# The stage ahead of attention in another order, with two buffers for turned rows, and VectorE in ScalarE's place for a copy in attention

**Profile.** How to read it: one execution, slowest core, us unless ns; L and a number is a source line. 1 busy time by engine, 2 the same in 40 slices (tenths; PEclk the granted TensorE clock), 3 DMA queues, 4 the chain that set the end, 5 groups by cost and what they waited for, 6 DMA issues and landing times. The chain is left out here.

```text
span 1810.3 us, 36724 instructions
## 1 busy us (share of the span) xinstructions
PE 1463.5 (81%) x12848; PEld 869.6 (48%) x12848; DVE 1166.5 (64%) x2742; ACT 716.1 (40%) x1073; POOL 429.5 (24%) x733
## 2 busy tenths in 40 slices
PE   4876999999999477489989989979955666398797
PEld 3443566666666233223333333333314553297597
DVE  3897455555554588587767767767708984565467
ACT  2221222222221243546556556656653332514414
POOL 1454000000000233411322322222222332516401
PEclk8898899999999788869999989999977786699899
DMA  4100000000000133331111121120012213611203
GB/s 124 28 0 1 1 0 0 0 0 0 0 0 1 55 108 119 111 56 20 25 33 19 21 37 19 19 37 2 2 44 81 83 39 100 143 50 50 48 4 49
DMA packets 91956, 69.29 MB, mean 38 GB/s; under 512 B 50081, under 2 KB 72481, under 8 KB 91553
## 3 DMA queue, kind: packets, MB, share of 16 engines
q1 hardware_dynamic: 90992, 66.75, 15.1%
q10 hardware_dynamic: 816, 0.59, 0.1%
HBM read 43.79 MB, written 23.13 MB: 37 GB/s over the span
## 5 line engine op out<-in xcount | busy, mean ns | idle before, releaser
L1142 DVE TENSOR_REDUCE MP<-PS 128x1 f32<-128x512 f32 (+3 forms) x768 | 383.5, 550 | 144.1 <-PE PS L1286 93.0
L1259 ACT ACTIVATE PT<-PS 128x1024 f32<-128x1024 f32 (+3 forms) x384 | 291.6, 812 | 166.7 <-PE PS L1332 166.2
L1282 PE MATMUL PS<-KS,QS 96*128 96x512 bf16 (+3 forms) x768 | 241.0, 348 | 46.8 <-DMA KS<-qk_parts 22.6
L1332 PE MATMUL PS<-QS,KS 99*128 99x512 bf16 (+3 forms) x768 | 192.0, 334 | 20.5 <-ACT PT L1259 10.1
L1215 POOL TENSOR_SCALAR_AFFINE_SELECT PT<-PT 128x256 f32<-128x256 f32 x256 | 102.1, 407 | 401.1 <-ACT PT L1259 399.3
L680 DVE TENSOR_TENSOR HH<-PS,SG 128x1024 f32<-128x1024 f32 x72 | 88.2, 1224 | 146.5 <-PE PS L774 135.6
L1282 PEld LDWEIGHTS PS<-KS,QS 96*128 96x128 bf16 x768 | 72.1, 99 | 226.6 <-DVE MP L1142 121.7
L728 ACT ACTIVATE SG<-PS 128x1024 f32<-128x1024 f32 x72 | 72.9, 1023 | 254.8 <-PE PS L768 254.7
L1309 PE MATMUL PS<-PT,VG 128*32 128x512 f32 (+3 forms) x1536 | 166.5, 506 | 5.6 <-POOL PT L1215 4.9
L757 PEld LDWEIGHTS PS<-WD,HH 128*128 128x128 f32 x1152 | 138.7, 192 | 30.6 <-issue 30.6
L774 PE MATMUL PS<-HT,WU 128*128 128x512 f32 x288 | 137.3, 599 | 10.7 <-DVE HH L680 10.7
(11 more groups left out here) (277 smaller groups left out, 2439.7 us busy)
## 6 DMA issues: line engine op xcount, KB each, us to landing
future_v<-VF SPq DMA_DIRECT2D x8, 1024.0 KB, 4.4
VF<-future_v SPq DMA_DIRECT2D x8, 1024.0 KB
qk_parts<-PARTS SPq DMA_DIRECT2D x24, 256.0 KB, 2.6
QS<-qk_parts SPq DMA_DIRECT2D x96, 64.0 KB
KS<-qk_parts SPq DMA_DIRECT2D x96, 64.0 KB
XR<-ht_mid SPq DMA_DIRECT2D x8, 512.0 KB, 19.5
h<-H SPq DMA_DIRECT2D x8, 256.0 KB, 2.4
H<-h SPq DMA_DIRECT2D x8, 256.0 KB
```

The lines of the kernel that those rows point to most:

```text
L1142: nc.vector.reduce_max(c.MP[:, t, half, h:h + 1], c.PS[:, max_bank(u), 0:w], X_AXIS).then_inc(max_taken, 1)
L1259: nc.scalar.activation(c.PT[:, u % 2, p, :, 0:w], c.PS[:, 2 * p:2 * p + 2, 0:w], ACT.Exp).then_inc(exp_done, 1)
L1282: last = nc.tensor.matmul(c.PS[:, bank, 0:w], c.QS[0:KM, slot, h, t * P:(t + 1) * P], c.KS[0:KM, slot, h, 512 * half:512 * half + w], star ...
L1332: mm = nc.tensor.matmul(c.PS[:, h, 0:w], c.KS[0:KA, g, h, s * P:(s + 1) * P], c.QS[0:KA, g, h, first:first + w], start=True, stop=True)
```

**Starting point.**

| what | value |
|---|---|
| time, median of 3 runs | 1814.21 us (1810.04 to 1818.56) |
| the profiled execution | 1812.12 us, its span 1810.3 us |
| PE busy | 1463.5 us, 81% of the span |
| DVE busy | 1166.5 us, 64% |
| ACT busy | 716.1 us, 40% |
| POOL busy | 429.5 us, 24% |
| granted TensorE clock, mean | 0.905 of full speed |
| stretch 603 to 760 us (`attention_inputs`) | PE 108.17, DVE 117.35, ACT 63.14, POOL 49.56 us busy; clock 0.89 |
| stretch 890 to 1020 us (inside `attention`) | PE 118.05, DVE 94.33, ACT 76.09, POOL 33.68 us busy of 130; clock 0.97 |

**Task.**

```python
h = _layernorm(x, axis=-1) * (1 + ca) + sa
x = x + ga * _L1_attn_ref(h, ...)
...
def _L1_attn_ref(x, W_qkvf, W_conv, W_proj, W_ff1, W_ff2, ln1_g, ln1_b, ln2_g, ln2_b):
    N_HEAD, FUTURE_DIM = 16, 4
    x = x + _future_attn_head(_layernorm(x, ln1_g, ln1_b), W_qkvf, W_conv, W_proj)
    h = _layernorm(x, ln2_g, ln2_b)
    x = x + jax.nn.gelu(h @ W_ff1, approximate=False) @ W_ff2
    return x
...
def _future_attn_head(h, W_qkvf, W_conv, W_proj):
    qkvf = h @ W_qkvf.T                       # q, k, v, f, 16 heads of 8
    attn = jnp.einsum('bhtd,bhsd->bhts', q, k) * hs ** (-0.5)
    ...
    up_future = jnp.einsum('bhtc,cdf->btfhd', f, W_conv).reshape(B, T, F, D)
    k_future = jnp.einsum('btfc,dc->btfd', up_future, W_qkvf[D:2 * D])
    future_attention = jnp.einsum('bhtd,bhtfd->bhtf', q, k_future)
    ...
    sm = jax.nn.softmax(full_attn, axis=-1)   # causal scores beside 4 future ones
    ...
    causal_x = jnp.einsum('bhts,bhsd->bhtd', sm_causal, v)
    new_x = (causal_x + future_x).transpose(0, 2, 1, 3).reshape(B, T, D)
    return new_x @ W_proj.T
```

**Modification.** In `attention_inputs` the loops over chunks are written out (no loop instruction), with semaphores counted from zero, and the order is another one. DVE puts the pieces of the next chunk's norms between the four products of a chunk, and a chunk's last product and its logits come after the next chunk's normed rows. PE turns the next chunk's rows between the third and the fourth batch, into banks 1 and 2, and makes its queries and keys right after the fourth; ACT takes the query and key products in two pieces between the batches. The turned rows (ZB) and the future values (VF) have two buffers each; the second norm has its own moments (MVH, VEH, RSTDH). GpSimd keeps v, then makes the third part, between the powers of the first and of the second norm. The maximum over the future logits is one instruction for four batches. `h_stats` and `normed`, not shown, are to H and O what `x_stats` and the first half of `modulated` are to X and XN. In `attention`, the turned sums are copied to ND by DVE in one instruction, placed between its maxima, where ACT made four; and DVE reduces the next group's first two maxima ahead of its copy of the shift.

```diff
--- before.py
+++ after.py
...
+            store_h(0)
+            for i in range(NC):
+                if i + 1 < NC:
+                    store_h(i + 1)
+                sp.wait_ge(s["qk_out"], i + 1)
+                sp.dma_start(scratch.qk[:, 0:8, i * P:(i + 1) * P], c.PARTS[:, 0:8, :]).then_inc(part_stored[0], 16)
+                sp.wait_ge(s["vf_out"], tok(i, B - 1))
+                sp.dma_start(scratch.vf[:, i, :, :].rearrange("b p n -> p b n"), c.VF[:, i % 2, :, :]
+                             ).then_inc(vf_stored[i % 2], 16)
+                sp.wait_ge(s["part2"], i + 1)
+                sp.dma_start(scratch.qk[:, 8:16, i * P:(i + 1) * P], c.PARTS[:, 8:16, :]
+                             ).then_inc(part_stored[1], 16)
+                sp.wait_ge(s["part3"], i + 1)
+                sp.dma_start(scratch.qk[:, 16:24, i * P:(i + 1) * P], c.PARTS[:, 16:24, :]
+                             ).then_inc(part_stored[2], 16)
...
+            def x_stats(i):
+                if i:
+                    dve.wait_ge(s["h_moments"], nth(i - 1, 1))
+                for h, _, batches in HALF_BATCHES:
+                    for b in batches:
+                        ins = nc.vector.bn_stats(c.ST[:, b, :], X4[:, b, i, :])
+                    ins.then_inc(s["x_stats"], 1)
+                if i:
+                    dve.wait_ge(s["x_normed"], nth(i - 1, 1))
+                for h, _, batches in HALF_BATCHES:
+                    dve.wait_ge(s["x_stats"], nth(i, h))
+                    for b in batches:
+                        ins = nc.vector.bn_aggr(c.MV[:, b, :], c.ST[:, b, :])
+                    ins.then_inc(s["x_moments"], 1)
+            def modulated(i):
+                for h, half, batches in HALF_BATCHES:
+                    dve.wait_ge(s["x_rstd"], nth(i, h))
+                    if i:
+                        dve.wait_ge(s["scaled"], nth(i - 1, h))
+                    for b in batches:
+                        ins = nc.vector.tensor_scalar(c.XN[:, b, :], X4[:, b, i, :], c.MV[:, b, 0:1],
+                                                      c.RSTD[:, b:b + 1], ALU.subtract, ALU.mult)
+                    ins.then_inc(s["x_normed"], 1)
                 for h, half, _ in HALF_BATCHES:
...
+                    dve.wait_ge(s["x_normed"], nth(i, h))
+                    if i:
+                        dve.wait_ge(s["h_done"], nth(i - 1, h))
                     nc.vector.tensor_tensor(c.Y[:, half, :], c.XN[:, half, :], c.MROW[:, 1, half, SCALE_A, :],
...
+                                            ALU.mult).then_inc(s["scaled"], 1)
+                if i:
+                    dve.wait_ge(s["h_stored"], 16 * i)
+                    dve.wait_ge(s["h_normed"], nth(i - 1, 1))
                 for h, half, _ in HALF_BATCHES:
...
+                    dve.wait_ge(s["scaled"], nth(i, h))
                     nc.vector.tensor_tensor(c.H[:, half, :], c.Y[:, half, :], c.MROW[:, 1, half, SHIFT_A, :],
...
+                                            ALU.add).then_inc(s["h_done"], 1)
...
+            def product(i, b):
+                dve.wait_ge(s["tok_mm"], tok(i, b))
+                dve.wait_ge(s["qv_out"], tok(i, b))
+                if i:
+                    dve.wait_ge(s["logit"], i)
+                nc.vector.tensor_tensor(c.FP[:, b, :, :], c.PS[:, BANKS[b % 2][1], :].rearrange(
+                    "p (f n) -> p f n", f=NF), bcast(c.QV[:, b, 0:D].unsqueeze(1), [P, NF, D]), ALU.mult
+                    ).then_inc(s["prod"], 1)
...
-            with dve.Fori(0, NC - 1) as i:
-                front(i + 1)
+                                  ).then_inc(s["big_out"], 1)
+            for i in range(NC):
+                if i:
+                    product(i - 1, 3)
+                    if i + 1 < NC:
+                        x_stats(i + 1)
+                    logits(i - 1)
+                product(i, 0)
+                if i + 1 < NC:
+                    modulated(i + 1)
+                product(i, 1)
+                if i + 1 < NC:
+                    h_stats(i + 1)
                 rest(i)
-                products(i, (0, 1))
-                norm(i + 1)
-                products(i, (2, 3))
-                logits(i)
-            rest(NC - 1)
-            products(NC - 1, range(B))
+                product(i, 2)
+                if i + 1 < NC:
+                    normed(i + 1)
+            product(NC - 1, 3)
             logits(NC - 1)
...
-            ln_rstd(nc, pool, c, lx, 0)
-            ln_rstd(nc, pool, c, lh, 0)
-            with pool.Fori(0, NC - 1) as i:
-                ln_rstd(nc, pool, c, lx, i + 1)
-                ln_rstd(nc, pool, c, lh, i + 1)
-                third_part(i)
+                                        ).then_inc(s["part3"], 1)
+            rstd(0, "x", c.MV, c.VE, c.RSTD)
+            rstd(0, "h", c.MVH, c.VEH, c.RSTDH)
+            for i in range(NC):
+                if i + 1 < NC:
+                    rstd(i + 1, "x", c.MV, c.VE, c.RSTD)
+                if i:
+                    keep_v(i - 1)
+                    third_part(i - 1)
+                if i + 1 < NC:
+                    rstd(i + 1, "h", c.MVH, c.VEH, c.RSTDH)
+            keep_v(NC - 1)
             third_part(NC - 1)
...
+            def normal(i):
                 for h, half, _ in HALF_BATCHES:
...
+                    act.wait_ge(s["turned"], nth(i, h))
+                    if i >= 2:
+                        act.wait_ge(s["tok_mm"], tok(i - 2, B - 1))
+                    nc.scalar.activation(c.ZB[:, i % 2, h * 256:h * 256 + 256], c.PS[:, 1 + h, 0:256], ACT.Identity,
+                                         scale=c.LNG[:, 0:1], bias=c.LNG[:, 1:2]).then_inc(s["z_ready"], 1)
+            def first_part(i, n):
+                act.wait_ge(s["qk_mm"], i + 1)
+                if i:
+                    act.wait_ge(part_stored[0], 16 * i)
+                    act.wait_ge(s["part3"], i)
+                scale = (HS ** -0.5, 1.0)[n]
+                nc.scalar.mul(c.QKF[:, 4 * n:4 * n + 4, :].rearrange("p b t -> p (b t)"), c.PS[:, 1 + n, :], scale)
+                last = nc.scalar.mul(c.PARTS[:, 4 * n:4 * n + 4, :].rearrange("p b t -> p (b t)"), c.PS[:, 1 + n, :],
+                                     scale)
+                if n:
+                    last.then_inc(s["qk_out"], 1)
+            def token(i, b):
+                act.wait_ge(s["tok_mm"], tok(i, b))
+                if i:
+                    act.wait_ge(s["v_kept"], i)
+                    act.wait_ge(s["prod"], tok(i - 1, b))
+                if i >= 2:
+                    act.wait_ge(vf_stored[i % 2], 16 * (i // 2))
+                nc.scalar.copy(c.QV[:, b, :], c.PS[:, BANKS[b % 2][0], 0:2 * D]).then_inc(s["qv_out"], 1)
+                nc.scalar.copy(c.VF[:, i % 2, b, :], c.PS[:, BANKS[b % 2][2], :]).then_inc(s["vf_out"], 1)
+            def second_part(i):
+                act.wait_ge(s["rest"], i + 1)
+                if i:
+                    act.wait_ge(part_stored[1], 16 * i)
+                nc.scalar.copy(c.PARTS[:, 8:16, :], c.QKF[:, :, :]).then_inc(s["part2"], 1)
+            act.wait_ge(s["loaded"], 16 * len(loads))
+            normal(0)
+            for i in range(NC):
+                token(i, 0)
+                first_part(i, 0)
+                token(i, 1)
+                first_part(i, 1)
+                token(i, 2)
+                if i + 1 < NC:
+                    normal(i + 1)
+                token(i, 3)
+                second_part(i)
...
+            def turn(i):
+                if i:
+                    pe.wait_ge(s["qk_out"], i)
+                for h, _, batches in HALF_BATCHES:
+                    pe.wait_ge(s["h_normed"], nth(i, h))
+                    turn_half(nc, c, 1 + h, 0, c.O, batches).then_inc(s["turned"], 1)
+            def query_key(i):
+                pe.wait_ge(s["z_ready"], nth(i, 1))
+                for n in range(2):
+                    last = nc.tensor.matmul(c.PS[:, 1 + n, :], c.WT[:, n * D:(n + 1) * D], c.ZB[:, i % 2, :],
+                                            start=True, stop=True)
+                last.then_inc(s["qk_mm"], 1)
+            def token(i, b):
+                bank = BANKS[b % 2]
+                n = tok(i, b) - 2
+                if n >= 1:
+                    pe.wait_ge(s["vf_out"], n)
+                    pe.wait_ge(s["prod"], n)
+                zb = c.ZB[:, i % 2, b * P:(b + 1) * P]
+                nc.tensor.matmul(c.PS[:, bank[0], 0:D], zb, c.WT[:, 0:D], start=True, stop=True)
+                nc.tensor.matmul(c.PS[:, bank[0], D:2 * D], zb, c.WT[:, 2 * D:3 * D], start=True, stop=True)
+                nc.tensor.matmul(c.PS[:, bank[1], :], zb, c.BIG[:, :, 0:D], start=True, stop=True)
+                nc.tensor.matmul(c.PS[:, bank[2], :], zb, c.BIG[:, :, D:2 * D], start=True, stop=True
+                                 ).then_inc(s["tok_mm"], 1)
...
+            last.then_inc(s["big_mm"], 1)
+            pe.wait_ge(s["big_out"], 1)
+            turn(0)
+            query_key(0)
```

(145 more changed lines are left out.)

88 lines of the change are left out of this document (30 added, 58 removed).

**Predicted.** The prediction took DVE to set the pace in the first stage and PE to bound attention. From 1814 us it took 4 us for the first stage and 10 us for attention: 1800 us, range 1784 to 1815 us.

**Effect.** The kernel now needs 1.5% less time.

| kernel | median | range, runs | ratio to before, 95% interval |
|---|---|---|---|
| before, measured beside it | 1815.41 us | 1810.04 to 1818.56, 4 | |
| after | 1787.1 us | 1786.67 to 1791.93, 4 | 0.9853 [0.9823, 0.9883] |

The kernel is 1.5% faster, 27 to 28 us. The profiled execution took 1787.06 us, its span 1785.4 us. By the two traces the 24.9 us between the spans fall as follows. A stretch is bounded by an event that both traces have.

A forecast was written before the change was run, and what follows sets the result against it.

The forecast's parts named there:

- attention's, 10 us: In attention, PE's waits until ACT has copied the turned sums: 21 us if all 32 cost 0.66 us, counted as 10 us.
- the first stage's, 4 us: In `attention_inputs`, the new order was to leave 0.5 us a chunk gained, 4 us over 8 chunks.
- DVE would give a third back: In attention, DVE must make its copy among its maxima, and so gives perhaps a third of the gain back.
- What was to go, 4.7 us a chunk: First stage: waits for GpSimd's powers 2.4 us, slowed writes of O 1.9, one maximum for four 0.4; 4.7 us a chunk.
- The third part on GpSimd: First stage: it now falls on DVE's XN writes and costs perhaps 0.5 us a chunk.
- The wait brought in: First stage: after the normed rows DVE idles through turning (about 1 us), then fourth batch and copy (2.7 us): 3.7 us.
- PE would idle here and its clock fall: First stage: turning and fourth batch take twice as long, 3.7 us more a chunk, 1826 us in all; slower given 0.09.

**Why the total was right and its two terms were not.**

The prediction was 1800 us, within 1784 to 1815, and the kernel took 1787.1 us, 27 to 28 us below before where 14 were forecast. The sign and the range held. Of its two terms attention's, 10 us, was much too small, and the first stage's, 4 us, did not come at all. The total was right in part by luck: the miss of one term, 16 us, was partly made up by the other's, 7 us by the traces.

**The main cause of the gain: in attention a PSUM bank is emptied sooner.** PE makes scores and maxima in one order, and the maxima take turns in three banks with the turned sums. Before, ACT emptied the bank of the turned sums, and in a group's first half its copy stood behind two exponentials: it began 2.98 us after the turning, and PE (0.60 us), DVE (1.42) and ACT (1.21) all stood. DVE begins it after 0.91 us. With no other change than DVE making this copy (and its first batch written out ahead of its loop) the time was 1786.1 us beside 1814.95, ratio 0.9854 [0.9808, 0.9900], as low as with the full change. With the full change, and ACT given back four copies and its waits at the old places, the kernel still took only 1791.97 us, and a group inside a batch 30.88 us, where it took 32.41 before. The Trainium skill, Perfetto Trace Analysis, section Tensor Engine Instruction (MATMUL, LD_WEIGHTS), calls ACT, DVE and GPSIMD "strict FIFO"; by that rule a ready copy cannot pass the exponentials, and the trace agrees (the copy at 887.37 us, right where the exponentials of 885.55 us let it in).

**The step that was mis-sized: attention's term, forecast at 10 us, measured at 26 us.** It was drawn from the 9.2 us in 14 waits that PE was seen to wait for ACT's copy, 0.66 us each, 21 us for 32 copies, cut to 10 because many would hide and DVE would give a third back. In the groups inside a batch that run at a clock of 1.00 the copy alone won 0.79 us a group, so that this part of the sum was about right. Three things were missing.
- Nothing is given back. From one pair of exponentials to the next it was 3.51 us before and 2.84 after, so a first half wins 0.67 us, all of the 0.66 us of the wait: DVE's copy of 0.30 us lies in time that DVE had spent waiting for PE.
- The order of the first two maxima was not in the sum at all. Before, PE's next maximum came 895.53 - 894.67 = 0.86 us after the turning of the shift, with a wait of 0.57 us; after, 893.68 - 893.55 = 0.13 us, without a wait. Alone it is worth 8.3 us of the whole (0.9953 [0.9935, 0.9971]) but only 0.25 us a group inside a batch; with the bank freed early it is worth 0.70 us there, though the whole times with and without it, 1783.68 and 1786.1 us, do not differ beyond their noise.
- The groups at the end of a batch won more than others. Of the 22.6 us by which the 15 group times differ, 11.0 us are in the three groups with a fallen clock (38.81, 39.78 and 41.65 us before; 36.69, 37.67 and 34.88 after), and the last of them ran at 0.88 of the clock before and at 0.95 after. The largest single difference, 6.8 us, is that one. There ACT's loop over batches turns, and PE waits for the next batch's first exponentials. By and large, the longer ACT stood, the longer PE stood and the lower was the clock (one profiled execution each):

| kernel | ACT stood, us | PE stood, us | clock | the group, us |
|---|---|---|---|---|
| before | 6.01 | 7.12 | 0.88 | 41.65 |
| first stage changed alone | 5.50 | 6.61 | 0.88 | 41.08 |
| order of two maxima alone | 5.98 | 7.08 | 0.87 | 40.68 |
| after, ACT's four copies put back | 4.31 | 5.43 | 0.91 | 38.31 |
| after | 2.85 | 2.63 | 0.95 | 34.88 |
| DVE's copy alone | 1.24 | 1.02 | 1.00 | 32.73 |
| attention changed alone | 1.24 | 1.02 | 1.00 | 31.97 |

So at this one place ACT's own work counts too: with its four copies back the group was 3.4 us longer. Why ACT stands for so long at its loop's turn, waiting for nothing that the profile shows, was not tried.

One group in the first batch won 34.08 - 30.90 = 3.2 us: before, DVE's loop over batches turned there, 2.75 us of idle DVE against 0.98 after, and in the new kernel the first batch is written out. The next batch shows the price at the same place, 33.81 us before and 36.47 us after with a clock of 0.91, so that only 0.5 us is left over the two.

**The step that failed: the first stage, forecast 4 us shorter, measured no shorter.** Changed alone it gave 1815.15 us beside 1814.95, ratio 1.0001 [0.9983, 1.0019]; in its trace the stage was 5.0 us longer, in that of the kernel with both changes 3.0. In the traces before and after a chunk went from 18.1 to 18.8 us. Term by term:
- What was to go, 4.7 us a chunk (DVE's waits for GpSimd's powers, its slow writes of O beside GpSimd's third part, three of four maxima), did go in large part. The writes of O fell from 821 to 344 ns, 1.9 us a chunk; of the 2.4 us of waits for GpSimd's powers 0.6 stayed, in front of O; the one maximum in place of four saved 0.16 us (0.60 against 0.76), not 0.4. In all 3.9 us were had.
- The third part on GpSimd now falls on XN, 508 against 343 ns, 0.66 us a chunk; 0.5 was forecast. The Trainium skill, SBUF — State Buffer, section SBUF: two separate sides, has GpSimd and a DVE operation of two ports share a port pair as "an exclusive lock"; the trace agrees, since XN that began at 727.65 us took 1.80 us for four with GpSimd's third part running to 728.61, and 1.10 us for four with the fourth batch ahead of the turning, where XN was no longer slowed.
- The wait brought in was the failing one: DVE stands after the normed rows until turning, fourth batch and copy are done. It was forecast at 3.7 us a chunk at the full clock; it was 4.6 to 5.5 us. PE has idled 4.9 us when the turning begins, and two matmuls of the fourth batch take up to 1.91 us instead of 1.02. The prediction had warned that PE would idle here and its clock fall, and had priced that at another 3.7 us a chunk, 1826 us in all; it came true in part, with 0.9 to 1.8 us a chunk. The sum of 3.9 less, 0.7 more and some 5.2 more is 2.0 us a chunk longer, where 0.7 was measured: short waits ahead of the old products, sums and maxima, some 0.6 us a chunk by their rows, went too, and the rest is not accounted for.
- The first chunk was left out. DVE now has nothing between the copy of BIG and the first product, and waits 8.01 us there; before it made the next chunk's norms at that time. Against it the entry into the stage won 3.7 us: before, DVE had waited 2.71 us for a first increment of a semaphore that SyncE makes only behind its loads, where the new kernel counts from zero and needs none, and it had stood 2.38 us ahead of its first instruction of the stage, against 0.87 after.

That this wait is the cause was tried: with both changes, but the fourth batch ahead of the turning, DVE waited 2.7 us a chunk ahead of its products, a chunk fell to 14.9 us and the whole kernel to 1759.56 us beside 1816.93, ratio 0.9684 [0.9659, 0.9709].

What stays open: where between a gain of 3.1 and a cost of 3.4 us the first stage as changed lies (the timed interval), and what sets how long ACT stands at its loop's turn, 2.85 us in the kernel after and 1.24 with the same attention behind the old first stage.

**What to carry to other kernels.**

When several engines take turns at a few PSUM banks, put the work that empties a bank on an engine whose queue is at that point anyway, and look, beside the row of one engine's wait, at the ends of groups and batches: here the 0.66 us of the wait row was right for a first half (0.67 won), and 16 of such halves make less than half of the 26 us. When work is moved between engines to fill one's idle time, write out what stands between its last output and its next input: here a batch placed behind the turning instead of ahead of it cost 27 us. Price what stands behind a gap on TensorE by rows at its lower clock where the traces show it fall: here pairs of matmuls took 1.91 us instead of 1.02 behind a gap of 4.89 us.

**What the runs showed of the hardware.**

- Four copies of 128x36 on ACT took 0.48 us from PSUM and one copy of 128x144 on DVE 0.30 us (0.58 us for four copies from SBUF on ACT).
- Four DVE operations on 128x128 fp32 took 1.10 us undisturbed and 1.80 us beside a GpSimd subtraction of 128x1024 that took 2.14 us. 0.70 us was lost, with 0.96 us of GpSimd's instruction left; before the change two such operations that began with GpSimd's instruction took 2.69 us instead of 0.60, 2.09 lost beside 2.12.
- Groups inside a batch took 30.6 to 32.7 us at a granted clock of 1.00. The one at the end of the third batch took 31.97 us at 1.00 where PE stood 1.02 us in it, 34.88 at 0.95 with 2.63 us, 38.31 at 0.91 with 5.43 us, and 41.65 at 0.88 with 7.12 us.
- At the turn of a loop an engine stood without a wait that the profile shows: ACT 6.01 us at the end of the third batch, PE 4.26 and 3.28 us at the ends of the first two. ACT's first exponential of each batch had a table load of 1.28 us ahead of it.
